# Two dense halves of 64 nodes beside each chunk instead of one: 1536 nodes by dense products and 416 gathered tiles, where 1024 and 548 were

## The chip, the cores and the metric

The kernel runs on one core of a Trainium2 chip. The time is the device time of one execution in microseconds. The core's engines, each with an instruction queue of its own, are TensorE (PE in the rows, with its weight loads as PEld), VectorE (DVE), ScalarE (ACT), GpSimd (POOL) and SyncE (SP). They wait for each other by semaphores. POOL issues the indirect DMAs (gathers of rows), SP the plain ones.

## The reference

A graph with 3125 nodes of 128 features and 103125 edges, sorted by destination, passes through two layers. Cut to what matters:

```python
# first part: three graph convolutions, each
hw = h @ W.T
agg = segment_sum(hw[src] * norm, dst)
h = elu(agg + b) + h
x = layernorm(x + concat(h0, h1, h2, h3) @ lin_w.T + lin_b)
# second part: relational convolution, 8 edge types from 4 bases
W = einsum('rb,bio->rio', w_comp, bases)
msg = x[edge_src] * edge_norm[:, None]
agg = segment_sum(msg, edge_type * N + edge_dst)
out = einsum('rni,rio->no', agg.reshape(R, N, -1), W)
x = layernorm(x + out)
```

The change is in the second part. Since every relation's matrix is a sum of four bases, an edge carries four numbers (its weight times the four entries of `w_comp` for its type), and the kernel needs, for every node and base, the sum of x[src] times that number over the node's edges.

## The kernel before, in words

The first part (to about 563 us) writes the adjacency counts into SBUF, runs three layers as dense products over them, and normalises. In its third layer it also prepares coefficients for the second part. For this, 128 consecutive edges beginning at each pair of nodes of the last 1024 nodes are fetched by POOL (L721), transposed by PE (L1457), copied by ACT (L849) and turned into coefficients by DVE (`windows`, L1104 to L1113, and `relation`, L1086 to L1093), between the third layer's products.

The second part treats the nodes in two ways, at the same time.

**Sparse.** The first 2101 nodes (`SN`) go in 16 full chunks of 128 nodes and a last one of 53. A chunk has 33 tiles of 128 edges (the last has 20): together 548. For each tile POOL gathers 128 rows of x by the edges' sources (L749), DVE builds a moving operand of 4 bases by a window of 48 nodes (`moving`, L1212), and PE multiplies them (`tile`, L1507) into PSUM banks 0 to 2. Tiles go in batches of three (11 in a chunk). Before each batch POOL does one tiny operation (L748) and waits until all but the last four batches before it are used (`AHEAD = 4`). DVE's operands have four buffers.

**Dense.** The last 1024 nodes (`DH = 16` halves of `DN = 64`) need no gather. For each pair of nodes ACT makes a one-hot matrix of its 128 edges' sources within a block of 125 (`onehots`, L872 and L879), DVE a moving operand (`quad`, L1224), and PE multiplies them (`quad`, L1519), four pairs at a time; ACT copies the result into a table (`evict`, L887). Eight of these quads make a half's table. Then 25 products with x itself (`dense`, L1525), one for each block of 125 sources, give the half's sums in bank 5, which ACT copies out (`copy_dense`, L903).

PE issues all of this in one order written out by hand. In chunk c stand its 33 tiles, the 8 quads of half c, one after every fourth tile, and the 25 dense products of half c-1, one after each tile from the fifth on. `finish` (L1535, after tile 14) and `finish_dense` (L1542, after the last tile) multiply the sums by the bases; DVE (`stats`, `stats_dense`, L1242 to L1254) and ACT (`root`, `root_dense`, L895 and L899) then normalise them. A chunk begins with three products by zeros (L1549), which clear the banks once DVE has folded the chunk before (`fold`, L1234 and L1235).

A quad depends on the engines in a ring. PE's quad k waits for ACT's one-hots k, for DVE's operand k, and for ACT's copy of quad k-1, as there is one pair of banks for it. ACT copies quad k and then makes the one-hots k+2; DVE's operand k waits for PE's quad k-2. Each engine takes its work in the order written.

Of the kernel before, what the change touches and what calls it, by code (L numbers as in the profile page):

```python
# [16 lines left out]
def build_program(nc, x, src, dst, etype, eweight, conv_w, conv_b, lin_w, lin_b, bases, w_comp, out):  # L17
    fp32, bf16 = mybir.dt.float32, mybir.dt.bfloat16
    i32, u32 = mybir.dt.int32, mybir.dt.uint32
    ALU = mybir.AluOpType  # L20
# [20 lines left out]
    DH = 16  # L41
    SN = N - DN * DH
    NCHK = -(-SN // P)
# [9 lines left out]
    assert NCHK == DH + 1 and DN == 8 * QD and PAIRS == P * PG  # L53
# [33 lines left out]
    with ctx:  # L87
# [83 lines left out]
        RB = CH * NBLK * 2  # L171
        h_old = [carve(RB * l, N, fp32, 4) for l in range(LAYERS)]
        basesS = carve(12544, NB * D, fp32, 4).rearrange("p (b d) -> p b d", b=NB)
        srcI = carve(14592, TS, u32, 4)
        dl = carve(16800, TS, fp32, 4)
        hiD = carve(19008, PAIRS, fp32, 4)
        nloD = carve(21056, PAIRS, fp32, 4)
        rawD = [carve((48000, 50048, 52096, 56576)[a], PAIRS, dt, 4).rearrange("p (g e) -> p g e", g=PG) for a, dt in enumerate((i32, i32, i32, fp32))]
        rawDf = [carve((48000, 50048, 52096, 56576)[a], PAIRS, fp32, 4).rearrange("p (g e) -> p g e", g=PG) for a in range(4)]
        tyE = carve(RB + 12544, EC, fp32, 4)  # L180
        wE = carve(RB + 16800, EC, fp32, 4)
        linbB = carve(RB + 21056, D, fp32, 4)
        nodeD = carve(RB + 21568, PAIRS, fp32, 4)
        dstD = hiD
        insD = carve(78592, PAIRS, fp32, 4)
        srcHi = carve(80640, PAIRS, fp32, 4)
        coef = carve(2 * RB + 12544, NB * EC, fp32, 4).rearrange("p (b t) -> p b t", b=NB)
        sD = [carve(at, DN * NB * NBLK, fp32, 4).rearrange("p (m n) -> p m n", n=DN) for at in (23104, 78144)]
# [20 lines left out]
        hotD = dinv_all[:, DH * D:DH * D + 8 * BLK].rearrange("p (s i v) -> p s i v", s=2, i=4)  # L209
# [159 lines left out]
        def blocks_of(j):  # L369
            return range(UBT * j, min(NBLK, UBT * (j + 1)))  # L370

# [217 lines left out]
        def _(sp):  # L589
# [41 lines left out]
            sp.dma_start(basesS[:, :, :], bases.rearrange("b i o -> i b o")).then_inc(s_back[0], 16)  # L631
# [3 lines left out]
            for l in range(1, LAYERS):  # L635
                sp.wait_ge(s_h, NCH * l)
                if l == LAYERS - 1:
                    sp.wait_ge(s_wjob, 4)
                sp.dma_start(h_old[l], hT[:, :]).then_inc(s_hs, 16)
            sp.wait_ge(s_agg, A0 + 4)  # L640
            sp.dma_start(xb[0:BLK], x.rearrange("(s p) d -> p s d", p=BLK)).then_inc(s_back[4], 16)

# [9 lines left out]
            with sp.If(covered == 1):  # L652
# [4 lines left out]
                sp.wait_ge(s_y, 1)  # L657
# [102 lines left out]
        def _(act):  # L760
# [104 lines left out]
            with act.If(covered == 1):  # L865
# [39 lines left out]
                def chunk(c, rank, half, following=True):  # L905

                    for k in range(QD):
                        if k == 0 and rank >= 2:
                            act.wait_ge(s_dp, c - 1)
# [689 lines left out]
```

## Time and profile before

| | before |
|---|---|
| median of 3 runs | 1285.64 us (1282.78 to 1286.19) |
| the profiled execution | 1284.98 us |
| its span, first to last instruction | 1283.2 us |
| PE busy | 1102.1 us (86%) |
| DVE busy | 839.1 us (65%) |
| ACT busy | 616.2 us (48%) |
| POOL busy | 620.5 us (48%) |
| mean granted clock of PE | 0.953 |

A row gives a start and a duration. Several instructions of one line in a row are merged, and "x8" counts them; each product of 32-bit floats is two records, so a quad of four products is x8. The bracket at the end is the engine's idle time before the row and what ended it. Durations of matmuls overlap, since they are pipelined and their ends are modelled: what a group costs in a full queue is the distance from its start to the start of the next one.

### The profile page before, as it was taken

Reading aid. Unit: us, or ns where it says so; the run is one execution under the profiler, and the core shown is the slowest. Engines: PE = TensorE matmul, PEld = TensorE weight load, DVE = VectorE, ACT = ScalarE, POOL = GpSimd, SP = SyncE. Lnnn points to the kernel's source line nnn. Section 1 sums busy time; section 2 is a strip of 40 time slices with the busy share of each in tenths; the row PEclk is TensorE's granted clock in tenths of the full one; section 3 lists DMA queues with packets and bytes.
Section 4 is the critical chain, followed back from the end, with each engine's and each line's share of the span. In section 5 each row is a group of like instructions: output and inputs, shape, how many; then the busy total and the mean of one; then the engine's idle time right before and its main releaser. Section 6 shows DMA issues by size and latency. Waiting matters only on the chain.

```text
span 1283.2 us, 22135 instructions
## 1 busy us (share of the span) xinstructions
PE 1102.1 (86%) x7197; PEld 876.3 (68%) x7214; DVE 839.1 (65%) x1950; ACT 616.2 (48%) x1554; POOL 620.5 (48%) x803
## 2 busy tenths in 40 slices
PE   2356898999999999947989998899989989998997
PEld 1245555567445644736888888888878878888886
DVE  3669899995366456665566666657665666566653
ACT  2158888885100300045545555555555555555540
POOL 4233000000410000017777787787777877777774
PEclk9567999999999999978999999999999999999998
DMA  5180000001000101042112222111111111211111
GB/s 142 42 261 1 2 1 1 1 2 51 26 9 1 51 1 51 1 103 59 53 54 55 55 54 55 53 54 52 54 53 54 53 55 54 54 54 52 53 54 40
DMA packets 45728, 61.62 MB, mean 48 GB/s; under 512 B 15787, under 2 KB 33688, under 8 KB 45029
## 3 DMA queue, kind: packets, MB, share of 16 engines
q0 software_dynamic: 18768, 38.73, 11.0%
q1 hardware_dynamic: 26900, 22.10, 6.2%
q8 instruction: 38, 0.62, 0.2%
q14 instruction: 22, 0.17, 0.0%
HBM read 49.09 MB, written 6.89 MB: 44 GB/s over the span
## 4 chain that ended last, share of the span: by engine, by line
POOL 36%; PE 27%; issue 20%; DVE 10%; DMA 3%; ACT 2%; POOLq 1%; DVEq 1%; SPq 0%; ACTq 0%
POOL arena L749 32%; PE ps L1390 19%; DVE arena L1031 6%; POOL arena L748 3%; PE ps L1379 2%; PE ps L1488 2%; PE ps L1507 1%; PE ps L1406 1%; DMA arena<-x_scratch,arena 1%; ACT arena L809 1%; PE ps L1525 1%; DVE arena L1005 1%; DMA dinv_col<-dinv_scratch 1%; ACT arena L807 1%; POOL arena L698 1%
## 5 line engine op out<-in xcount | busy, mean ns | idle before, releaser
L749 POOL DMA_INDIRECT arena<-x_scratch,arena x548 | 520.3, 950 | 139.3 <-issue 127.9
L1390 PE MATMUL ps<-arena,u 125*128 125x480 fp8e5 (+1 forms) x1575 | 361.0, 354 | 0.8 <-ACT arena L809 0.8
L1507 PE MATMUL ps<-hT,arena 128*128 128x192 f32 (+8 forms) x1492 | 297.2, 311 | 64.2 <-DMA arena<-x_scratch,arena 62.3
L1507 PEld LDWEIGHTS ps<-hT,arena 128*128 128x128 f32 x1492 | 234.3, 193 | 116.7 <-issue 48.7
L887 ACT COPY arena<-ps 125x400 f32<-125x400 f32 x256 | 113.5, 495 | 319.2 <-PE ps L1519 307.0
L1224 DVE SCALAR_TENSOR_TENSOR u<-ps,arena 128x200 f32<-128x200 f32 x512 | 182.2, 419 | 128.1 <-PE ps L1519 119.1
L1212 DVE SCALAR_TENSOR_TENSOR hT<-ps,arena 128x192 f32<-128x192 f32 x548 | 191.4, 410 | 89.7 <-PE ps L1507 81.9
L1525 PE MATMUL ps<-arena 125*128 125x256 f32 x800 | 240.5, 384 | 0.0
L1390 PEld LDWEIGHTS ps<-arena,u 125*128 125x128 bf16 x1575 | 151.2, 97 | 104.2 <-ACT arena L809 1.0
L1519 PE MATMUL ps<-u,dinv_all 128*125 128x200 f32 x1024 | 198.5, 337 | 0.0
L1031 DVE TENSOR_TENSOR arena<-arena 128x2048 bf16<-128x2048 bf16 (+2 forms) x158 | 188.7, 1255 | 12.2 <-PE ps L1379 8.6
L1519 PEld LDWEIGHTS ps<-u,dinv_all 128*125 128x125 f32 x1024 | 178.4, 190 | 5.2
L1379 PE MATMUL ps<-arena 128*128 128x125 bf16 x1256 | 149.4, 233 | 36.8 <-DVE arena L1031 34.6
L1379 PEld LDWEIGHTS ps<-arena 128*128 128x128 bf16 x1256 | 107.4, 104 | 89.0 <-DVE arena L1031 52.3
L872 ACT ACTIVATE dinv_all<-arena 128x125 f32<-128x125 f32 x512 | 162.6, 398 | 0.0
L1525 PEld LDWEIGHTS ps<-arena 125*128 125x128 f32 x800 | 140.7, 191 | 0.8
L721 POOL DMA_INDIRECT arena<-in_dst_dram,wpos x4 | 4.3, 1069 | 223.6 <-PE ps L1390 222.7
L807 ACT CAST arena<-ps 128x500 fp8e5<-128x500 f32 x157 | 91.8, 585 | 41.0 <-PE ps L1379 30.0
L809 ACT ACTIVATE arena<-ps,minus 128x500 bf16<-128x500 f32 x157 | 110.2, 702 | 0.0
L824 ACT ACTIVATE work<-work 128x480 f32<-128x480 f32 (+1 forms) x21 | 12.1, 578 | 197.2 <-DVE work L1072 197.2
L879 ACT ACTIVATE dinv_all<-dinv_all,onesf 128x500 f32<-128x500 f32 x128 | 91.1, 712 | 4.2
L1070 DVE TENSOR_TENSOR work<-ps,dinv_all 128x480 f32<-128x480 f32 (+1 forms) x21 | 13.1, 622 | 94.1 <-PE ps L1390 94.1
(169 smaller groups left out, 742.4 us busy)
## 6 DMA issues: line engine op xcount, KB each, us to landing
arena<-x_scratch,arena POOLq DMA_INDIRECT x548, 2.5
arena<-hT SPq DMA_DIRECT2D x3, 1562.5 KB, 7.0
arena<-in_x_dram SPq DMA_DIRECT2D x2, 1562.5 KB
edge_scratch<-arena SPq DMA_DIRECT2D x5, 403.0 KB, 7.7
dinv_all<-dinv_scratch SPq DMA_DIRECT2D x1, 1562.5 KB, 15.4
h_scratch<-hT SPq DMA_DIRECT2D x1, 1562.5 KB, 8.5
x_scratch<-arena SPq DMA_DIRECT2D x6, 250.0 KB
arena<-edge_scratch SPq DMA_DIRECT2D x4, 274.0 KB, 11.5
```

The source lines that it names most:

```text
L749: nc.gpsimd.indirect_dma_start(out=gat[:, j, :], out_offset=None, in_=x1_d, in_offset=bass.IndirectOffsetOnAxis(ap=idxg[:, j:j + 1], axis= ...
L809: nc.scalar.activation(above[k % SLOTS], counts, ACT.Relu, bias=minus7[:, 0:1], accum_out=over[:, k:k + 1]).then_inc(s_adj, 1)
L872: ins = nc.scalar.activation(hotD[:, k % 2, i, :], iota_l[:, :], ACT.Abs, bias=nloD[:, ds(c * (4 * QD) + (4 * k + i), 1)])
L887: ins = nc.scalar.copy(o, ps[0:BLK, 6 + w, 0:2 * NB * CODES].rearrange("p (n m t) -> p m n t", n=2, t=2))
L1031: V.tensor_tensor(hot[pair][a][:, 0:GRP * groups, 0:w, :], iota_v[:, None, 0:w, :].broadcast_to([P, GRP * groups, w, 2]), codes[:, :, None ...
L1212: ins = V.scalar_tensor_tensor(mov[:, q % MS, i, :, :], ps[:, 4:5, 0:WN].broadcast_to([P, NB, WN]), dl[:, ds(c * TPB + (BT * q + i), 1)], ...
L1224: ins = V.scalar_tensor_tensor(movD[:, k % 2, i, :, :], ps[:, 4:5, 0:CODES].broadcast_to([P, NB, CODES]), hiD[:, ds(c * (4 * QD) + (4 * k ...
L1379: last = T.matmul(ps[:, 3 + slot, QW * g:QW * (g + 1)], hot[slot // 2][0][:, GRP * (slot % 2) + g, :, h], hot[slot // 2][1][:, GRP * (slot ...
L1390: return T.matmul(ps[:, agg_bank(l, c), 0:CW[c]], u[0:BLK, s, k, :], region[:, s, 0:CW[c]], start=(first and s == 0 and k == 0), stop=(end ...
L1507: last = T.matmul(o, gat[:, j, :], mov[:, q % MS, j % BT, :, a - LO[j]:b - LO[j]], start=False, stop=False, skip_group_check=True)
L1519: last = T.matmul(ps[0:BLK, 6 + i // 2, at:at + NB * CODES], hotD[:, k % 2, i, :], movD[:, k % 2, i, :, :].rearrange("p b v -> p (b v)"), ...
L1525: last = T.matmul(ps[:, 5, 0:NB * DN].rearrange("p (b n) -> p b n", b=NB), xb[0:BLK, s, :], sD[half][0:BLK].rearrange("p (b v) n -> p b v ...
```

## The change

Each of the now 12 full chunks has two dense halves beside it. The dense nodes are 24 halves (1536 nodes), the sparse ones 1589: 12 chunks of 33 tiles and one of 20, which makes 416 tiles. Gathers still go in batches of three.

```diff
     AHEAD = 4
     GB = [0, 12, 24, TPB]
     DN = 64
-    DH = 16
+    NCHK = 13
+    DH = 2 * (NCHK - 1)
     SN = N - DN * DH
-    NCHK = -(-SN // P)
     LNODES = SN - P * (NCHK - 1)
     LTILES = -(-(LNODES * TPB) // P) + 6
     TS = TPB * (NCHK - 1) + LTILES
-    assert NCHK == DH + 1 and DN == 8 * QD and PAIRS == P * PG
+    QC = 2 * QD
+    assert NCHK == -(-SN // P) and DN == 8 * QD and PAIRS == P * PG
```

In each chunk PE has 16 quads (one at the chunk's head, then one after every second tile) and 50 dense products: the 25 of the chunk before's second half with the tiles 0 to 12, the 25 of its own first half after the tiles 16 to 28, two to a tile. There are two `finish_dense` and one `finish`.

```diff
-                def chunk(c, rank, half, count=TPB):
+                def chunk(c, rank, count=TPB):
+
+                    full = count == TPB
+                    if full:
+                        quad(c, 0, rank == 0)
                     if rank >= 1:
+                        pe.wait_ge(s_se, c * QC)
+                        pe.wait_ge(s_da, c * 2 - 1)
+                        for s in range(4):
+                            dense(s, 1)
                         pe.wait_ge(s_fold, c)
                     for bank in (2, 0, 1):
                         T.matmul(ps[:, bank, 0:NB * P], zeros[:, 0:P], zeros[:, 0:NB * P], start=True, stop=False, skip_group_check=True)
                     for j in range(count):
                         tile(c, j, count)
                         if rank >= 1:
-                            if j == 4:
-                                pe.wait_ge(s_se, c * QD)
-                            for s in ((j - 4,) if count == TPB else (2 * j - 8, 2 * j - 7)):
+                            if j == 1:
+                                if rank >= 2:
+                                    pe.wait_ge(s_dv, c * 2 - 2)
+                                finish_dense(c * 2 - 2)
+                            for s in (2 * j, 2 * j + 1):
+                                if 4 <= s < NBLK:
+                                    dense(s, 1)
+                            if j == 13:
+                                pe.wait_ge(s_dv, c * 2 - 1)
+                                finish(c - 1)
+                            if j == 20:
+                                pe.wait_ge(s_fv, c)
+                                finish_dense(c * 2 - 1)
+                        if full:
+                            if j % 2 == 1 and j < 2 * QC - 1:
+                                quad(c, (j + 1) // 2, rank == 0)
+                            if j == 16:
+                                pe.wait_ge(s_se, c * QC + QD)
+                                if rank >= 1:
+                                    pe.wait_ge(s_da, c * 2)
+                            for s in (2 * j - 32, 2 * j - 31):
                                 if 0 <= s < NBLK:
-                                    dense(s, 1 - half)
-                        if count == TPB and j % 4 == 3 and j // 4 < QD:
-                            quad(c, j // 4, rank == 0)
-                        if j == 14 and rank >= 1:
-                            finish(c - 1, rank)
-                    if rank >= 1:
-                        finish_dense(c - 1)
```

DVE and ACT follow. On DVE, and on ACT, with the places where the two halves are normalised:

```diff
+                    full = count == TPB
                     for q in range(-(-count // BT)):
+                        if q == 0 and full:
+                            quad(c, 0, rank == 0)
                         moving(c, q, rank == 0, min(BT, count - BT * q))
-                        if count == TPB:
-                            for k in range(QD):
-                                if (4 * k + 3) // BT == q:
-                                    quad(c, k, rank == 0)
                         if q == 0 and rank >= 1:
                             indices(c, 1, count)
-                        if q == 1 and rank >= 1:
                             fold(c - 1)
                             indices(c, 2, count)
-                        if q == 2 and rank >= 2:
-                            stats_dense(c - 2)
+                        if full:
+                            for k in range(1, QC):
+                                if (2 * k - 1) // BT == q:
+                                    quad(c, k, rank == 0)
                         if q == 3 and rank >= 1:
+                            stats_dense(c * 2 - 2)
+                        if q == 4 and rank >= 1:
                             dve.wait_ge(s_mu, c * TB + 2)
                             V.tensor_tensor(aggf[:, :, :].rearrange("p b n -> p (b n)"), ps[:, 2, 0:NB * P], acc[:, :], ALU.add).then_inc(s_af, 1)
-                        if q == 5 and rank >= 2:
-                            norm_dense(c - 2, rank == 2)
-                        if q == at_stats and rank >= 1:
-                            if rank == 1:
-                                dve.wait_ge(s_x1r, 48)
+                        if q == 5 and rank >= 1:
+                            norm_dense(c * 2 - 2, rank == 1)
+                        if q == 6 and rank >= 1:
                             stats(c - 1)
-                        if q == at_norm and rank >= 1:
+                        if q == (8 if full else 6) and rank >= 1:
                             norm(c - 1, rank == 1)
                         if q == 7:
                             indices(c + 1, 0, following)
+                        if q == 9 and rank >= 1:
+                            stats_dense(c * 2 - 1)
+                        if q == 10 and rank >= 1:
+                            norm_dense(c * 2 - 1, False)
```

```diff
+                        if k == 0 and not first:
+                            copy_dense(c * 2 - 2)
+                        if k == QD and not first:
+                            copy_dense(c * 2 - 1)
+                        evict(c, k)
+                        if k < QC - 2:
                             onehots(c, k + 2)
                         elif following:
-                            onehots(c + 1, k + 2 - QD)
-                        if k == 0 and rank >= 2:
-                            root_dense(c - 2)
-                        if k == 4 and rank >= 1:
+                            onehots(c + 1, k + 2 - QC)
+                        if k == 3 and not first:
+                            root_dense(c * 2 - 2)
+                        if k == 8 and not first:
                             root(c - 1)
-                        if k == 6 and rank >= 1:
-                            copy_dense(c - 1)
+                        if k == 12 and not first:
+                            root_dense(c * 2 - 1)
```

The loops now take one chunk a turn, where those of PE and ACT took two. The windows of edges are 768 pairs instead of 512: 24 fetches and 24 transposes instead of 16, half of them moved behind the third layer's first column block, into banks in groups of three, and two copies of ACT wait for them there.

```diff
+            def node_windows(turn):
+
+                for a in (2 * turn, 2 * turn + 1):
+                    for g in range(PG):
+                        last = T.transpose(three(a)[:, g // 2, P * (g % 2):P * (g % 2) + P], rawDf[a][:, g, :], ident[:, :])
+                    last.then_inc(s_wjob, 1)
+
+                    node_windows(0)
                 for c in range(NCH):
                     if l == LAYERS - 1 and c == 1:
-                        pe.wait_ge(s_wev, 4)
+                        node_windows(1)
+                        pe.wait_ge(s_wev, 2)
```

SBUF addresses are laid out anew, the coefficients of sparse and dense edges are two tensors, the one-hots lie in `arena` instead of `dinv_all`, and the load of the bases comes later.

How the instructions stand, word for word as they are issued; the bracket names the semaphores waited for.

PE before, middle of a chunk, from one quad (L1519) to the next. L1507 is a tile, L1525 a dense product, "x3" the rest of a quad; the register rows set the value of the wait that follows.

```order
L1513 REGISTER_ALU
L1519 MATMUL ps<-u,dinv_all 125x200 [waits quad_copied,dense_moving_ready,source_onehots_ready]
L1519 MATMUL ps<-u,dinv_all 125x200 x3
L1507 MATMUL ps<-hT,arena 128x4x48
L1525 MATMUL ps<-arena 128x256
L1500 REGISTER_ALU [waits gathered3]
L1507 MATMUL ps<-hT,arena 128x4x48 [waits moving_ready]
L1525 MATMUL ps<-arena 128x256
```

The last two rows come twice more before the next quad: four tiles and four dense products between quads. PE after, the same place, two quads (L1535 now; L1523 is a tile, L1541 a dense product).

```order
L1529 REGISTER_ALU
L1535 MATMUL ps<-u,arena 125x200 [waits quad_copied,dense_moving_ready,source_onehots_ready]
L1535 MATMUL ps<-u,arena 125x200 x3
L1523 MATMUL ps<-hT,arena 128x4x48
L1541 MATMUL ps<-arena 128x256 x2
L1516 REGISTER_ALU [waits gathered3]
L1523 MATMUL ps<-hT,arena 128x4x48 [waits moving_ready]
L1541 MATMUL ps<-arena 128x256 x2
L1529 REGISTER_ALU
L1535 MATMUL ps<-u,arena 125x200 [waits quad_copied,dense_moving_ready,source_onehots_ready]
```

Two tiles and four dense products stand between quads: twice the quads and twice the dense products for each tile.

ACT after, in a chunk, where the first half is normalised (`root_dense`, L904, between the one-hots 5 and the copy of quad 4). L884 ends a set of one-hots, L892 is a copy of a quad.

```order
L884 ACTIVATE arena<-arena,onesf 128x500 [waits distances_ready]
L904 ACTIVATE arena<-arena,epst 64x1 [waits dense_variance]
L892 COPY arena<-ps 125x100x4 [waits quad_built]
```

Before, this square root (L899) stood between the copies of the quads 0 and 1. What it waits for, `dense_variance`, comes from DVE's `stats_dense`, which after the change stands behind DVE's operand 6 (and, for the second half, behind operand 15). DVE after, at that place (L1230 is one of four parts of a quad's operand, L1257 to L1260 are `stats_dense`):

```order
L1228 REGISTER_ALU
L1230 ISA [waits quad_built]
L1230 SCALAR_TENSOR_TENSOR u<-ps,arena 128x200
L1255 ISA
L1257 ISA [waits dense_transformed]
L1257 TENSOR_TENSOR arena<-ps,dinv_all 64x128
L953 REGISTER_ALU
L1258 BN_STATS arena<-arena 64x6 [waits dve_chain]
```

Operand 6's first row waits for PE's quad 4, and the statistics stand behind it; before, they stood behind an operand whose quad PE had long passed.

## Rows read from the trace of the kernel before

**Rows 1.** The page's shares of the chain that ended last, by line.

```profile
POOL arena L749 32%; PE ps L1390 19%; DVE arena L1031 6%; POOL arena L748 3%; PE ps L1379 2%; PE ps L1488 2%; PE ps L1507 1%; PE ps L1406 1%; DMA arena<-x_scratch,arena 1%; ACT arena L809 1%; PE ps L1525 1%; DVE arena L1005 1%; DMA dinv_col<-dinv_scratch 1%; ACT arena L807 1%; POOL arena L698 1%
```

**Rows 2.** The chain of waits within one chunk, 829 to 871 us.

```profile
by line: POOL arena L749 62.8%; issue 33.3%; POOL arena L748 5.5%; POOLq L747 0.6%; POOLq L745 0.5%; POOLq L752 0.2%; POOLq L739 0.1%; POOLq L738 0.1%
```

**Rows 3.** Timeline of POOL: start, duration, line, idle before. One batch.

```profile
838.39 0.96 POOL L749 DMA_INDIRECT arena<-x_scratch,arena  x1 [0.15 <-issue]
839.66 0.95 POOL L749 DMA_INDIRECT arena<-x_scratch,arena  x1 [0.30 <-issue]
...
842.23 0.95 POOL L749 DMA_INDIRECT arena<-x_scratch,arena  x1 [0.15 <-issue]
```

**Rows 4.** Busy time in one chunk: PE, PEld, DVE, ACT, POOL, clock, DMA.

```profile
829.38:871.53 42.15, 38.60 (x223) 34.70 (x223) 27.11 (x85) 22.66 (x60) 33.57 (x44) 1.00 0.19 54
```

**Rows 5.** Waits of PE, 640 to 1240 us: total, times, longest.

```profile
PE ps L1507 <- DMA arena<-x_scratch,arena: 36.9, 40, 1.6
PE ps L1549 <- DVE arena L1235: 10.1, 14, 0.7
```

**Rows 6.** Timeline of PE within one chunk.

```profile
828.95 0.59 PE L1549 MATMUL ps<-arena 128*128 128x512 bf16 x2 [0.72 <-DVE arena L1235]
...
836.77 0.49 PE L1507 MATMUL ps<-hT,arena 128*128 128x192 f32 x2
837.10 0.59 PE L1525 MATMUL ps<-arena 125*128 125x256 f32 x2
837.53 1.52 PE L1519 MATMUL ps<-u,dinv_all 128*125 128x200 f32 x8
838.88 0.49 PE L1507 MATMUL ps<-hT,arena 128*128 128x192 f32 x2
...
845.93 1.05 PE L1535 MATMUL ps<-arena 128*128 128x128 f32 x8
...
865.99 1.58 PE L1507 MATMUL ps<-hT,arena 128*128 128x148 f32 x12
867.40 1.56 PE L1519 MATMUL ps<-u,dinv_all 128*125 128x200 f32 x8
```

**Rows 7.** Timeline of PE in the last chunk, two dense products to a tile.

```profile
1262.86 0.49 PE L1507 MATMUL ps<-hT,arena 128*128 128x192 f32 x2
1263.19 1.03 PE L1525 MATMUL ps<-arena 125*128 125x256 f32 x4
1264.06 0.49 PE L1507 MATMUL ps<-hT,arena 128*128 128x192 f32 x2
```

**Rows 8.** Timeline of ACT around one quad.

```profile
834.16 0.89 ACT L887 COPY arena<-ps 125x400 f32<-125x400 f32 x2 [4.53 <-PE ps L1519]
...
836.85 0.28 ACT L899 ACTIVATE arena<-arena,epst 64x1 f32<-64x1 f32 x1
839.09 0.89 ACT L887 COPY arena<-ps 125x400 f32<-125x400 f32 x2 [1.96 <-PE ps L1519]
```

**Rows 9.** Timeline of DVE: a quad's operand, the statistics, the next operands.

```profile
829.98 1.42 DVE L1224 SCALAR_TENSOR_TENSOR u<-ps,arena 128x200 f32<-128x200 f32 x4
831.31 0.27 DVE L1251 TENSOR_TENSOR arena<-ps,dinv_all 64x128 f32<-64x128 f32 x1
...
831.95 0.17 DVE L1254 BATCH_NORM_AGGREGATE arena<-arena 64x2 f32<-64x6 f32 x1
...
839.23 1.43 DVE L1224 SCALAR_TENSOR_TENSOR u<-ps,arena 128x200 f32<-128x200 f32 x4 [0.95 <-PE ps L1519]
```

**Rows 10.** Timeline of PE: the first tiles of the first chunk.

```profile
579.10 3.89 PE L1507 MATMUL ps<-hT,arena 128*128 128x84 f32 x16 [13.76 <-DMA arena<-x_scratch,arena]
```

**Rows 11.** The whole timeline's end: the last tiles, and the last DMA.

```profile
1272.87 1.14 PE L1507 MATMUL ps<-hT,arena 128*128 128x192 f32 x6
...
1279.88 0.27 SPq L668 DMA_DIRECT2D out_dram<-arena  x1
```

**Rows 12.** Timeline of PE in the third layer: the transposes.

```profile
429.95 1.91 PE L1457 MATMUL ps<-ident,arena 128*128 128x128 f32 x16
```

More of the change, by code:

```diff
@@ L179, in build_program @@
[L179 to L184, printed above, removed]
+        h_old = [carve(at, N, fp32, 4) for at in (0, 18944, 48000)]
+        basesS = carve(94016, NB * D, fp32, 4).rearrange("p (b d) -> p b d", b=NB)
+        srcI = carve(12544, TS, u32, 4)
@@ new lines, in build_program @@
+        dl = carve(14208, TS, fp32, 4)
+        nloD = carve(15872, PAIRS, fp32, 4)
+        hiD = carve(90880, PAIRS, fp32, 4)
+        RAWD = (48000, 51072, 60544, 63616)
+        rawD = [carve(RAWD[a], PAIRS, dt, 4).rearrange("p (g e) -> p g e", g=PG) for a, dt in enumerate((i32, i32, i32, fp32))]
+        rawDf = [carve(RAWD[a], PAIRS, fp32, 4).rearrange("p (g e) -> p g e", g=PG) for a in range(4)]
+        tyE = carve(31456, EC, fp32, 4)
+        wE = carve(36192, EC, fp32, 4)
+        linbB = carve(40928, D, fp32, 4)
@@ L370, in blocks_of, with three @@
             return range(UBT * j, min(NBLK, UBT * (j + 1)))
+        def three(a):
+            bank, n = (1, 1, 5, 5)[a], PAIRS // 3
+            return ps[:, bank:bank + 3, n * (a % 2):n * (a % 2) + n]
         def agg_bank(l, c):
@@ L847, in _ @@
                     for a, o in enumerate((dstD, nloD, tyE[:, DC:EC], wE[:, DC:EC])):
-                        act.wait_ge(s_wjob, a + 1)
-                        nc.scalar.copy(o, ps[:, 1 + a, 0:PAIRS]).then_inc(s_wev, 1)
+                        act.wait_ge(s_wjob, a // 2 * 2 + 2)
+                        nc.scalar.copy(o.rearrange("p (k n) -> p k n", k=3), three(a)).then_inc(s_wev, 1)
                 for c in range(NCH):
@@ L1081, in relation @@
             def relation(r, dense):
-                lo, n, k = (DC, PAIRS, 1) if dense else (0, DC, 2)
-                part = lambda v: v.rearrange("p (k n) -> p k n", k=k)
-                relw = ps[:, 5:5 + k, 0:n // k]
+                lo, n, coef = (DC, PAIRS, coefD) if dense else (0, DC, coefS)
+                part = lambda v: v.rearrange("p (k n) -> p k n", k=2)
+                relw = ps[:, 5:7, 0:n // 2]
                 link(V.scalar_tensor_tensor(relw, part(tyE[:, lo:lo + n]), float(r), part(wE[:, lo:lo + n]), ALU.is_equal, ALU.mult))
@@ L1562, in chunk @@
-                    if rank >= 1:
-                        finish_dense(c - 1)
-                chunk(0, 0, 0)
-                chunk(1, 1, 1)
-                with pe.Fori(1, DH // 2) as i:
-                    chunk(i * 2, 2, 0)
-                    chunk(i * 2 + 1, 2, 1)
-                chunk(NCHK - 1, 2, 0, LTILES)
-                finish(NCHK - 1, 2)
+                            if j == 1:
+                                if rank >= 2:
+                                    pe.wait_ge(s_dv, c * 2 - 2)
+                                finish_dense(c * 2 - 2)
@@ L1571, in _ @@
+                    if not full:
+                        pe.wait_ge(s_fv, c)
+                        finish_dense(c * 2 - 1)
+                chunk(0, 0)
+                chunk(1, 1)
+                with pe.Fori(2, NCHK - 1) as c:
+                    chunk(c, 2)
+                chunk(NCHK - 1, 2, LTILES)
+                pe.wait_ge(s_dv, DH)
+                finish(NCHK - 1)
             with pe.Else():
```

117 lines of the change are left out of this document (50 added, 67 removed).

## The prediction

> **What bounds the kernel now.** I read the chain first. By lines of the page, the gathers of POOL (L749) hold 32% of the chain that ended last [rows 1], more than anything else; asked for one chunk of the second part, the chain holds only POOL: gathers 62.8%, and 33.3% "issue", the gaps between them [rows 2]. POOL's timeline shows why: a batch of three gathers begins at 838.39 and the next at 842.23, so 3.84 us, with no gap longer than 0.30 us [rows 3]. Eleven batches are 42.2 us, and PE's chunk, from one row of zeros to the next, is 42.15 [rows 4]. So in the second part POOL sets the pace. PE is not far behind: it is busy 38.60 of the 42.15 us [rows 4], and what it waits for is the gathered rows (36.9 us in 600) and the fold (10.1 us) [rows 5]. DVE (27.11) and ACT (22.66) have room [rows 4].
>
> A reader who stops at "POOL sets the pace" would price the change at 132 gathers fewer: 132/3 x 3.84 = 169 us saved. That holds only if PE can take what replaces them. So the sum must be made on PE.
>
> **PE's prices**, as distances from one start to the next where its queue is full [rows 6]: a tile inside the chunk 0.33 us (836.77 to 837.10); a dense product 0.43 (to 837.53); a quad 1.35 (to 838.88); a tile whose window crosses the chunk's edge, which takes two products, 1.41/3 = 0.47 (865.99 to 867.40); `finish` 1.05, and I take the same for `finish_dense`, which has as many records; the zeros 0.6. In the last chunk, where two dense products already stand behind a tile, tile and pair take 1.20 us, 0.33 + 2 x 0.43: packing them closer makes none cheaper [rows 7]. By the windows of L1507 (start P*j/TPB - 21, width 48), 12 of the 33 tiles cross the edge (0 to 5, 27 to 32).
>
> Before, one chunk: 21 x 0.33 + 12 x 0.47 = 12.5 for tiles, 25 x 0.43 = 10.8, 8 x 1.35 = 10.8, zeros 0.6, two finishes 2.1: 36.8 us. Waits are 47.0 us in 600 [rows 5], or 3.3 a chunk. That makes 40.1 of 42.15; the missing 2.05 us are small issue gaps at first tiles of batches and at quads, which no row names.
>
> After, one chunk: the same tiles 12.5, 50 x 0.43 = 21.5, 16 x 1.35 = 21.6, zeros 0.6, three finishes 3.15: 59.35, and with the same 2.05 of gaps 61.4 us. POOL still needs 42.2 us for it, so it is hidden from now on, by 19 us a chunk. PE becomes the bound.
>
> **What PE now waits for.** The added quads bring in the ring of PE, ACT and DVE. ACT needs 2.7 us a quad (834.16 to 836.85) and starts 0.2 us after PE's next start (838.88 to 839.09) [rows 8]; 16 quads are 43 us of ACT in 61, fine on average. DVE has 27.1 now; eight more operands of 1.33 (829.98 to 831.31) and one more set of statistics and norm make some 40 [rows 9]. So neither is a bound; only their places matter. With 3.9 us from quad to quad (two tiles, four dense products, the quad, 0.15 of gap), I walk through a chunk:
> - The first square root of a half stands between one-hots 5 and the copy of quad 4, and waits for statistics that stand behind DVE's operand 6, which waits for PE's quad 4. From quad 3's end: quad 4 ends at 3.9, DVE starts 0.35 later (838.88 to 839.23) and needs 1.33 for the operand and 0.81 for the statistics (831.31 to 831.95 + 0.17) [rows 9]: 6.4. The root takes 0.3, the copy of quad 4 0.9 [rows 8]: 7.6. PE is at quad 5 at 6.4 and waits 1.2 us. Queued behind PE's wait are all tiles and dense products; behind ACT's the copy and the next one-hots.
> - The second half's root stands the same way behind operand 15: 1.1 us (a crossing tile more in between).
> - Quad 8 stands only two tiles after quad 7 (0.66), and the copy of 7 takes 0.2 + 0.9: 0.45 us.
> - At the chunk's head, the first dense products wait for ACT's copy of the sum, which stands behind copy 15 and a set of one-hots of an ACT that is late from the second root: 0.65 us.
>
> Together 3.4 us. Before, this root (836.85) stood where its statistics (done at 832.12) were 4.7 us old, and cost nothing [rows 8, 9]. The trace has no such wait, so I bound it: below by 0 (the walk wrong, everything early), above by 16 quads that each wait for a copy's end, 0.3 us each, and doubled gaps, 4.8 + 2 = 6.8 us. I take 3.4, since every term has a row. A chunk is then 64.8 us.
>
> The fold is now covered by a quad and four dense products (3 us against its 0.7): the 0.7 us a chunk that PE waits for it today goes. The waits for gathers go too. Both are inside the sum, which starts from prices, not from 42.15.
>
> **Before the second part.** Eight transposes more, 1.91/16 = 0.12 each [rows 12]: 0.95 us on PE, which is the path there. Longer DVE instructions in the third layer, 768 for 512 columns, lie beside PE's products. Eight more fetches by POOL lie well ahead of their use. In the second part SP stores three results a chunk instead of two; a norm waits for the store one before, a third of a chunk old. The later load of the bases is hidden. I cost those at nothing; if that cover fails it is 1 to 3 us.
>
> **The sum, against the profiled execution.**
> - First tile: 579.1 [rows 10] + 0.95 = 580.0.
> - First chunk: two tiles at the starting rate, 3.89/4 = 0.97 each [rows 10], and a quad at that rate, 2.7: 584.6. Quads 2 to 8 have only two tiles between them, so ACT's 2.7 us sets the pace: 18.9, 603.5. Then 17 tiles (6.45), 25 dense products (10.75), 7 quads (9.45) and 1.1 of gaps: 631.3.
> - Eleven chunks of 64.8: 712.8, to 1344.1.
> - Last chunk: 25 dense 10.75, zeros 0.6, 20 tiles 7.4, two finishes 2.1, gaps 1.3: 22.2, to 1366.3.
> - From the last tile (1272.87 + 3 x 0.33 = 1273.9) to the end of the span, 1283.2 [rows 11], is the same work: 9.3, to 1375.6.
>
> The time of that execution lay 1.8 us over its span, which gives 1377.4, and it lay 0.7 under the median: 1378. That is 92 us or 7% slower.
>
> **The rivals.**
> 1. PE is the bound but the ring costs nothing: 61.4 a chunk, 11 x 3.4 = 37 less, 1341. For it: in the chunks before, PE waits for no copy and no one-hots [rows 5]. Against it: the order of the roots.
> 2. The ring costs at every quad: 68.2 a chunk or a little more, 11 x 3.4 = 37 more and up to 1440. For it: PE has one pair of banks for the quads. Against: 2.3 us lie between quads where a copy needs 1.1.
> 3. POOL loses its pace too. Operands of DVE grow from 8 to 16 quads a chunk; were each gather held until such a group of 1.33 us has ended, a batch were 3.84 + 4.0 = 7.8 us, a chunk 86, and the time about 1378 + 11 x 21 = 1610. Against it stands a gather of 0.95 us (839.66) wholly under a group of DVE (839.23 to 840.66), beside one of 0.96 (838.39) while DVE was mostly idle [rows 3, 9]. The Trainium skill's page "SBUF — State Buffer" has such a rule in its "Summary: rules for kernel authors": when DVE and GpSimd contend for their shared port, "the second one to issue fully blocks until the first finishes". [...]
> 4. Not slower: PE's chunk is shorter than the prices say, since the start distances were read in a queue that gathers pace. To end at 1284 the eleven chunks need 64.8 - 94/11 = 56.3 us each, less than the bare prices (59.35), so all gaps and waits would have to vanish and the prices shrink by 5%. Against: the distances are the same in every chunk and in the last [rows 6, 7].
>
> **How the numbers follow.** My forecast (a wait of 2 to 5 us a chunk, 1360 to 1395) gets 0.60, rival 1 0.17, rival 2 0.18, rival 3 0.02, rival 4 0.03. The range, 1338 to 1422, takes in rival 1 and half of rival 2, and leaves out under 2 in 10. About 0.3% is what a measurement can tell from no change. Only rival 4 is not slower: faster 0.02, within 0.3% 0.01, slower 0.97.
>
> **What would show it.** In the changed kernel the chain within a chunk should be PE's lines, not L749's successor; POOL should have idle time of some 20 us a chunk with its release by PE; a window from one row of zeros to the next should be 62 to 68 us, with PE busy over 90% of it; ACT's one long wait should be at L904 for DVE, twice a chunk, and PE should wait at the quads 5 and 14. The starts of quads and tiles should have the distances above. If chunks take under 60 us, the prices are wrong; if POOL is on the chain, the whole argument is.

## The result, and the profile after

The changed kernel takes 1370.92 us (median of 8 runs, 1368.88 to 1372.52), the kernel before in the same comparison 1283.46 (1281.69 to 1286.19). The ratio is 1.0678, 95% interval 1.0665 to 1.069: 6.8% slower. The prediction said 1378, and slower. The profiled execution took 1370.38 us with a span of 1368.6.

The page of the changed kernel, its chain by engine and by line, the group of its gathers and that of POOL's tiny operation ahead of each batch (busy us, mean ns | idle before them):

```profile
PE 67%; DVE 12%; ACT 8%; issue 7%; DMA 3%; POOL 1%; DVEq 1%; ACTq 1%; SPq 0%; POOLq 0%
PE ps L1399 17%; PE ps L1535 17%; PE ps L1541 17%; PE ps L1523 8%; DVE arena L1036 6%; ACT arena L877 3%; ACT arena L892 2%; PE ps L1557 2%; PE ps L1388 2%; DVE u L1230 2%; PE ps L1504 2%; PE ps L1415 1%; ACT arena L814 1%; PE ps L1550 1%; ACT arena L884 1%
...
L754 POOL DMA_INDIRECT arena<-x_scratch,arena x416 | 394.5, 948 | 131.1 <-issue 122.9
...
L753 POOL TENSOR_TENSOR arena<-epst 128x1 f32<-128x1 f32 x139 | 27.1, 195 | 268.6 <-PE ps L1523 197.1
```

POOL led the chain before with 32% [rows 1]. Now it holds 1%, and in its place stand the quads (L1535), the dense products (L1541) and the tiles (L1523), all of PE. A gather costs what it did, 948 ns; 132 fewer saved nothing, since they left the chain altogether. POOL now waits before its tiny operations for PE's tiles (L1523), 197.1 us in all, or about 16 us a chunk where the prediction had some 20: PE paces POOL.

One chunk, from one row of zeros to the next (the columns are those of [rows 4]: length, then busy time of PE, PEld, DVE, ACT, POOL, then clock):

```profile
827.80:892.11 64.31, 60.90 (x344) 56.04 (x345) 39.20 (x122) 44.72 (x118) 33.42 (x44) 1.00 0.13 36
```

Its length went from 42.15 to 64.31, while the number of full chunks fell from 16 to 12. PE is busy in 95% of it. What PE waits for (total us, times, longest) and what ACT waits for, both from 700 to 1300 us, some 9.3 chunks:

```profile
PE ps L1535 <- ACT arena L892: 25.1, 28, 1.2
PE ps L1541 <- ACT arena L908: 6.2, 18, 0.4
...
ACT arena L892 <- PE ps L1535: 117.9, 84, 3.5
ACT arena L904 <- DVE arena L1260: 62.2, 19, 3.3
```

Nothing is left of [rows 5]: the gathered rows and the fold no longer hold PE up. In their place PE waits for ACT's copy of a quad (L892) three times a chunk and for ACT's copy of the sum (L908) twice. The last row names the cause, ACT's root of a half (L904), which waits 3.3 us for DVE's statistics twice a chunk. All three engines at that place, PE first, then ACT, then DVE:

```profile
842.22 1.52 PE L1535 MATMUL ps<-u,arena 128*125 128x200 f32 x8
...
845.10 1.03 PE L1541 MATMUL ps<-arena 125*128 125x256 f32 x4
847.30 1.59 PE L1535 MATMUL ps<-u,arena 128*125 128x200 f32 x8 [1.18 <-ACT arena L892]
...
857.03 1.59 PE L1535 MATMUL ps<-u,arena 128*125 128x200 f32 x8 [0.42 <-ACT arena L892]
...
846.10 0.29 ACT L904 ACTIVATE arena<-arena,epst 64x1 f32<-64x1 f32 x1 [3.28 <-DVE arena L1260]
846.30 0.85 ACT L892 COPY arena<-ps 125x400 f32<-125x400 f32 x2
...
843.92 1.43 DVE L1230 SCALAR_TENSOR_TENSOR u<-ps,arena 128x200 f32<-128x200 f32 x4 [2.31 <-PE ps L1535]
845.26 0.27 DVE L1257 TENSOR_TENSOR arena<-ps,dinv_all 64x128 f32<-64x128 f32 x1
...
845.90 0.17 DVE L1260 BATCH_NORM_AGGREGATE arena<-arena 64x2 f32<-64x6 f32 x1
```

Read it as a relay. PE's quad 4 (842.22) ends at 843.6; DVE then makes operand 6 (843.92) and only behind it the statistics, done at 846.07; ACT takes the root (846.10) and only behind it the copy of quad 4 (846.30), done at 847.15; PE may start quad 5 at 847.30, and waited 1.18 us by the bracket. (The two dense products from 845.10 need 0.87 us, so the queue stood still from 845.97 on, 1.33 us. The profile counts idle time from the modelled end of the record before, 846.12, which is 0.16 us past the point where a next product could have started.)

The end of the program: the last DMA of SP is issued here.

```profile
1365.22 0.28 SPq L673 DMA_DIRECT2D out_dram<-arena  x1
```

### The profile page after: what moved, and what is told of

It is laid out like the page before. It is cut to its first block, busy times and chain, and to the rows that moved or that the text cites. A ratio compares the mean times of both kernels' runs of the same rounds, so it can differ in the third digit from the quotient of the medians.

```text
span 1368.6 us, 24127 instructions
## 1 busy us (share of the span) xinstructions
PE 1211.6 (89%) x7781; PEld 989.6 (72%) x7794; DVE 884.5 (65%) x2074; ACT 789.9 (58%) x2014; POOL 494.3 (36%) x635
## 4 chain that ended last, share of the span: by engine, by line
PE 67%; DVE 12%; ACT 8%; issue 7%; DMA 3%; POOL 1%; DVEq 1%; ACTq 1%; SPq 0%; POOLq 0%
PE ps L1399 17%; PE ps L1535 17%; PE ps L1541 17%; PE ps L1523 8%; DVE arena L1036 6%; ACT arena L877 3%; ACT arena L892 2%; PE ps L1557 2%; PE ps L1388 2%; DVE u L1230 2%; PE ps L1504 2%; PE ps L1415 1%; ACT arena L814 1%; PE ps L1550 1%; ACT arena L884 1%
## 5 line engine op out<-in xcount | busy, mean ns | idle before, releaser
L1230 DVE SCALAR_TENSOR_TENSOR u<-ps,arena 128x200 f32<-128x200 f32 x768 | 273.5, 419 | 260.5 <-PE ps L1535 260.4
L754 POOL DMA_INDIRECT arena<-x_scratch,arena x416 | 394.5, 948 | 131.1 <-issue 122.9
L1535 PE MATMUL ps<-u,arena 128*125 128x200 f32 x1536 | 299.0, 338 | 41.4 <-ACT arena L892 31.0
L1541 PE MATMUL ps<-arena 125*128 125x256 f32 x1200 | 312.6, 382 | 7.7 <-ACT arena L908 7.6
L1535 PEld LDWEIGHTS ps<-u,arena 128*125 128x125 f32 x1536 | 260.5, 189 | 55.4 <-issue 53.0
L892 ACT COPY arena<-ps 125x400 f32<-125x400 f32 x384 | 168.9, 491 | 160.0 <-PE ps L1535 159.0
L877 ACT ACTIVATE arena<-arena 128x125 f32<-128x125 f32 x768 | 244.0, 398 | 0.0
L1541 PEld LDWEIGHTS ps<-arena 125*128 125x128 f32 x1200 | 216.2, 190 | 32.2 <-issue 8.5
L1523 PE MATMUL ps<-hT,arena 128*128 128x192 f32 (+3 forms) x1132 | 214.4, 301 | 9.4 <-DMA arena<-x_scratch,arena 9.4
L1523 PEld LDWEIGHTS ps<-hT,arena 128*128 128x128 f32 x1132 | 185.4, 192 | 23.9 <-DMA arena<-x_scratch,arena 9.9
L1218 DVE SCALAR_TENSOR_TENSOR hT<-ps,arena 128x192 f32<-128x192 f32 x416 | 147.0, 409 | 8.4 <-PE ps L1523 4.0
L884 ACT ACTIVATE arena<-arena,onesf 128x500 f32<-128x500 f32 x192 | 136.7, 712 | 6.2
L753 POOL TENSOR_TENSOR arena<-epst 128x1 f32<-128x1 f32 x139 | 27.1, 195 | 268.6 <-PE ps L1523 197.1
```

The costliest lines, as they stand in the source:

```text
L754: nc.gpsimd.indirect_dma_start(out=gat[:, j, :], out_offset=None, in_=x1_d, in_offset=bass.IndirectOffsetOnAxis(ap=idxg[:, j:j + 1], axis= ...
L877: ins = nc.scalar.activation(hotD[:, k % 2, i, :], iota_l[:, :], ACT.Abs, bias=nloD[:, ds(c * (4 * QC) + (4 * k + i), 1)])
L884: nc.scalar.activation(hq, hq, ACT.Relu, bias=onesf[:, 0:1], scale=-1.0).then_inc(s_ho, 1)
L892: ins = nc.scalar.copy(o, ps[0:BLK, 6 + w, 0:2 * NB * CODES].rearrange("p (n m t) -> p m n t", n=2, t=2))
L1218: ins = V.scalar_tensor_tensor(mov[:, q % MS, i, :, :], ps[:, 4:5, 0:WN].broadcast_to([P, NB, WN]), dl[:, ds(c * TPB + (BT * q + i), 1)], ...
L1230: ins = V.scalar_tensor_tensor(movD[:, k % 2, i, :, :], ps[:, 4:5, 0:CODES].broadcast_to([P, NB, CODES]), hiD[:, ds(c * (4 * QC) + (4 * k ...
```

## The experiments

Ratios are against runs of the kernel before on the same chip; "period" is the distance of two rows of zeros of PE.

**1 and 2: is it the place of the roots, and what is left when the listed waits are gone?** The first moves the two roots of the halves behind one more quad.

```diff
-                        if k == 3 and not first:
+                        if k == 4 and not first:
                             root_dense(c * 2 - 2)
-                        if k == 12 and not first:
+                        if k == 13 and not first:
                             root_dense(c * 2 - 1)
```

> The changed kernel, with ACT's two square roots of the dense halves one place later (after the one-hots 6 and 15 instead of 5 and 14), so that DVE's statistics are there when ACT asks. Theory of the prediction (PE is the bound at 59.4 us of work a chunk, and two of its waits come from these roots): PE's waits of 1.1 and 1.2 us before the quads 5 and 14 go, and a chunk falls from 64.3 to 62.1 us; 11 chunks, about 25 us less than the changed kernel: 1346 us, ratio to the kernel before 1.049. Rival (the waits only stand where they are because PE's ring with ACT has a rate of its own): they come back at other quads, and the time stays at 1371, ratio 1.068.

Measured: 1344.80 us (1343.59 to 1345.38), ratio 1.0457 (1.044 to 1.0475), period 61.69. The second adds to it that ACT copies the first half's sum ahead of the one-hots behind quad 15, and that `finish` stands at tile 15:

```diff
-                        if k == 0 and not first:
-                            copy_dense(c * 2 - 2)
                         evict(c, k)
+                        if k == QC - 1:
+                            copy_dense(c * 2)
...
-                            if j == 13:
+                            if j == 15:
```

> The roots as in the run before; besides, ACT copies the first half's sum right behind the copy of quad 15, ahead of the next one-hots, and PE's product of the chunk's sum by the bases stands after tile 15 instead of 13, between the quads 7 and 8. Theory: the waits at the chunk's head (0.44 us) and at the quads 7 to 8 and after (0.42 and 0.24) go too, so a chunk has no wait left: 64.3 - 3.35 = 61.0 us, 37 us less than the changed kernel, 1334 us, ratio 1.039. That would still be slower than the kernel before by 50 us, since PE's work alone is 59.4 us a chunk. Rival (the ring has a rate of its own): over 1350 us.

Measured: 1329.39 us (1328.74 to 1330.02), ratio 1.0339 (1.0322 to 1.0357), period 60.32. PE's waits from 700 to 1200 us in the first run:

```profile
PE ps L1541 <- ACT arena L908: 5.5, 16, 0.4
PE ps L1535 <- ACT arena L892: 3.3, 8, 0.4
```

In the second run this view is empty, and this is its chunk:

```profile
756.31:816.63 60.32, 60.23 (x344) 56.04 (x345) 39.20 (x123) 44.86 (x118) 33.52 (x45) 1.00 0.15 38
```

So the order of ACT's and PE's instructions around the roots and the copy of the sum was worth 4.0 us a chunk, some 41 us in all. With every listed wait gone, PE's chunk is 60.32 us, busy to 99.9%, and the kernel is still 3.4% slower than before. The rest of the loss is PE's work, but for some half a microsecond a chunk. An empty view does not mean that nothing waits, as it lists idle times from 0.15 us on, counted behind the modelled end. Two places in this chunk:

```profile
780.32 0.49 PE L1522 MATMUL ps<-hT,arena 128*128 128x192 f32 x2
780.79 1.59 PE L1534 MATMUL ps<-u,arena 128*125 128x200 f32 x8
...
785.11 0.49 PE L1522 MATMUL ps<-hT,arena 128*128 128x192 f32 x2
785.63 1.10 PE L1540 MATMUL ps<-arena 125*128 125x256 f32 x4
```

A tile costs 0.33 us in a full queue; here the next instruction starts 0.47 and 0.52 us after it, and its group takes 1.59 and 1.10 us for the usual 1.52 and 1.03, as behind a named wait. With 0.22 us before the zeros, these places make 0.55 us a chunk.

**3: does POOL still count after the change?** The third tile of each batch uses the rows gathered for the second, so a third of the gathers is left out.

```diff
                         for j in range(GB[g], min(count, GB[g + 1])):
...
+                            if j % BT == 2:
+                                continue
```

> The changed kernel with two gathers in each batch of three instead of three; the third tile multiplies the second one's rows, which leaves a third of the edges' rows out of the result. POOL's work falls by a third, PE's, DVE's and ACT's stays. Theory (POOL is hidden since the change): within 3 us of the changed kernel, 1371 us, chunks of 64.3 us. Rival (gathers still hold PE in places): 10 us or more less.

Measured: 1371.53 us (2 runs), ratio 1.0668, period 64.30. A third of POOL's work taken out changed nothing: POOL is covered.

**4: the same edit on the kernel before.** It shows what PE alone needs there.

> The kernel before with two gathers in each batch of three instead of three; the third tile multiplies the second one's rows, which leaves a third of the edges' rows out of the result. Theory (POOL sets the pace of 42.15 us a chunk, PE is next at 38.9): a chunk falls to PE's 38.9 us, not to two thirds; 16 x 3.3 = 53 us less, about 1231 us, ratio 0.959. Rival (PE was the bound all along, waits for gathers are small slack): 1284 us. Rival (PE has no work near that of POOL): 28 us a chunk, 1060 us.

Measured: 1201.61 us (2 runs), ratio 0.9347 (0.9328 to 0.9365). The expected direction, but 29 us more than expected. The chunk, and PE's waits from 640 to 1150 us:

```profile
684.94:722.38 37.44, 36.72 (x222) 34.96 (x223) 26.93 (x84) 22.65 (x60) 23.06 (x34) 1.00 0.17 42
...
PE ps L1551 <- DVE arena L1237: 10.1, 14, 0.7
```

37.44 us is the prediction's bare price of 36.8 us plus 0.7 for the fold, to 0.1 us. What the prediction had added on top, "2.05 us of small issue gaps", is no cost of PE's own: it went with the late rows. Compared start by start with the chunk of the kernel before that begins at 828.95, the 4.7 us that went are 2.75 us of named waits for gathered rows, 1.1 us of waiting too short for a bracket or covered by the modelled end of the product before, and 0.8 us because the first product behind such a stop takes 0.10 us longer. In the kernel before, at the first tile of a batch (851.22):

```profile
850.27 0.49 PE L1507 MATMUL ps<-hT,arena 128*128 128x192 f32 x2
850.60 0.59 PE L1525 MATMUL ps<-arena 125*128 125x256 f32 x2
851.22 0.59 PE L1507 MATMUL ps<-hT,arena 128*128 128x192 f32 x2
851.65 0.60 PE L1525 MATMUL ps<-arena 125*128 125x256 f32 x2
```

The product before this tile takes 0.62 us for 0.43, the tile 0.43 for 0.33, and no row has a bracket: 0.29 us at one batch. PE's slack in the kernel before was 42.15 - 37.44 = 4.7 us a chunk, not the 3.3 that this run was expected to give back. Of the 29 us missed, 22 are the 15 later chunks (37.44 for 38.9).

**5: half of the dense products left out of the changed kernel.**

```diff
                 def dense(s, half):
+                    if s % 2:
+                        return
```

> The changed kernel with every second product of xb with a table of node pairs left out (12 of the 25 of each half, so 24 a chunk; part of the sums is therefore not computed). Nothing else moves: quads, copies, one-hots, gathers as they are. Theory (TensorE's own work sets the chunk of 64.3 us): 24 x 0.43 = 10.3 us go from it. Part is given back at the two roots, since the way from quad 4 over DVE's statistics and ACT's root to the copy keeps its 6.6 to 7.6 us while PE arrives at quad 5 a microsecond earlier: some 2 us a chunk. Chunk 56 us (55 to 57.5), time about 1270 us (1258 to 1290), ratio to before 0.99. Rival A (the ring of PE, ACT and DVE has a rate of its own near 4 us a quad, whatever stands between): chunk stays near 64, time 1365. Rival B (nothing is given back): chunk 54.0, time 1248.

Measured: 1294.88 us (2 runs), ratio 1.0069 (1.0049 to 1.0089). Both rivals fall, but the theory's 1270 is missed too, by 25 us. The chunks take 57.4 or 59.05 us, but for the first and the last, and 57.95 in the mean of eleven against the 56 expected. The two waits at the roots came out at 2.05 and 1.94 us, and with the three small ones they are 5.1 a chunk; 60.32 - 10.3 + 5.1 makes 55.1. What is missing is in these two rows of PE and the window from the first of them (1.43 us is the same distance from quad to tile in the changed kernel, 847.30 to 848.73):

```profile
708.14 2.71 PE L1535 MATMUL ps<-u,arena 128*125 128x200 f32 x8 [2.05 <-ACT arena L892]
710.65 0.84 PE L1523 MATMUL ps<-hT,arena 128*128 128x192 f32 x2
...
708.14:712.00 3.86, 3.86 (x12) 3.73 (x13) 0.96 (x3) 2.84 (x9) 0.94 (x1) 0.56 0.12 34
```

Behind a wait of 2.05 us PE's granted clock was 0.56 over the next 3.86 us, most of them thus at 1.2 instead of 2.4 GHz. Quad, tile and one dense product took 3.86 us instead of 1.43 + 0.33 + 0.43 = 2.19 for the same instructions: 1.7 us on top of the wait. From 640 to 1240 us this stood behind 14 of the 20 waits of 1.90 to 2.05 us; behind the other six the quad took 1.59 us, as at 940.93, and why is open. Chunks of 57.4 us have one such stretch, chunks of 59.05 two. In the changed kernel, whose longest wait is 1.18 us, it did not happen:

```profile
847.30:852.00 4.70, 4.70 (x26) 4.49 (x27) 2.92 (x8) 4.39 (x12) 1.94 (x3) 1.00 0.11 28
```

With one or two of them, 55.1 becomes 56.8 or 58.5: the step between the two lengths is right, and 0.6 us is left unexplained. Of the 25 us missed, 21 are these chunks (11 x 1.95); the first zeros stood 2.75 us later (574.40 for 571.65), which is scatter of the preparation.

**6 and 7: how much can be laid on PE before it counts?** In the kernel before, 7 or 23 of the 25 dense products of a half are issued twice.

```diff
                             for s in ((j - 4,) if count == TPB else (2 * j - 8, 2 * j - 7)):
                                 if 0 <= s < NBLK:
                                     dense(s, 1 - half)
+                                    if s >= NBLK - 1 - 7 and s < NBLK - 1:
+                                        dense(s, 1 - half)
```

> The kernel before with the last 7 of the 25 products of a half but one (s = 17 to 23) each issued twice (the sum then counts these blocks twice): 7 x 0.43 = 3.0 us more of TensorE's work in a chunk of 42.15 us. Theory (TensorE's bare chunk is 36.8 us plus 0.7 for the fold, as the run with fewer gathers showed with 37.44, and the rest of 42.15 is waiting for gathers): 40.5 us, still hidden under POOL's 42.15; time 1283 to 1287, ratio 1.000 +- 0.003. Rival (the 2.05 us of issue gaps of the prediction are real): 42.15 - 1.9 + 3.0 + a little = 42.6 us, time 1290 to 1293, ratio 1.005.

> The kernel before with 23 of the 25 products of a half (s = 1 to 23) each issued twice (the sum counts them twice): 23 x 0.43 = 9.9 us more of TensorE's work a chunk. Theory: 37.44 + 9.9 = 47.3 us a chunk instead of 42.15, 15 chunks x 5.2 + 9.9 in the last = 88 us, time about 1373 (1362 to 1384), ratio 1.068. The kernel before then has the changed kernel's size of time with its old order: what sets the time changes from POOL to TensorE at about 11 products more. Rival (real gaps of 2.05 us beside it): 49.4 a chunk, time about 1404.

Measured with 7: 1288.69 us (8 runs), ratio 1.0021 (1.001 to 1.0032). Measured with 23: 1374.12 us (2 runs), ratio 1.0685 (1.0663 to 1.0706), 1 us from what was expected. PE's waits with 7 more, 700 to 1200 us, and the chunk with 23 more:

```profile
PE ps L1549 <- DVE arena L1235: 8.6, 12, 0.7
PE ps L1507 <- DMA arena<-x_scratch,arena: 5.3, 12, 1.4
```

```profile
718.11:765.49 47.38, 46.66 (x268) 43.72 (x269) 27.09 (x84) 22.66 (x60) 33.55 (x45) 1.00 0.19 49
```

3.0 us more work a chunk left the period at 42.18 us (14 chunks, 663.18 to 1253.64; in the kernel before 42.17, 660.22 to 1250.54), where the rival with real gaps asked for 42.6, and used up most of the waits for gathers (5.3 us where [rows 5] has 36.9 in a stretch 1.2 times as long). The time lies 1.7 us above the range expected, and the 2.1 us between the medians are more than "no change": the traces show 0.1 us in these 14 chunks and 0.6 in the last one (from its zeros to the end of the span 33.26 us for 32.66). What else the two profiled executions differ by lies before the second chunk, where nothing was added, so the rest is not placed. 9.9 us more made the chunk 37.44 + 9.9 = 47.3, as measured. So the chunk is the longer of POOL's 42.15 us and PE's bare sum, and PE's 36.8 us of prices hold in this kernel at both loads at which PE is the bound (4 and 7).

**8: a version on that rule.** If both engines should be full, a half must be larger, not a second one added. One half of 80 nodes stands beside each chunk instead of 64: a quad behind every third tile.

```diff
-    DN = 64
-    DH = 16
+    DN = 80
+    DH = 15
...
-    QD = 8
+    QD = 10
...
-                        if count == TPB and j % 4 == 3 and j // 4 < QD:
-                            quad(c, j // 4, rank == 0)
+                        if count == TPB and j % 3 == 2 and j // 3 < QD:
+                            quad(c, j // 3, rank == 0)
```

> The order of the kernel before (one dense half beside each chunk), with halves of 80 nodes instead of 64 and 15 of them: 1200 nodes dense, 15 full chunks and a last one of 5 nodes, in which 20 tiles are still issued; a quad behind every third tile, so 10 a chunk; the root, the copy of the sum and the tables of pairs are placed to fit. POOL's chunk stays 42.15 us. TensorE's bare chunk: tiles 12.5, 10 quads 13.5, 25 products of 320 columns at 0.53 (0.33 for 192 and 0.43 for 256 columns, so 0.1 for 64 more) 13.3, zeros 0.6, two finishes 2.1, fold 0.7: 42.7 us. Theory (the chunk is the longer of POOL's 42.15 and TensorE's bare sum, a few tenths more where both are full): 43 us in 14 chunks. Against the kernel before: one chunk less -42.15, 14 x 0.85 = +12, the last chunk's products +2.5, preparation +1.5: 26 us less, time about 1259 (1250 to 1270), ratio 0.980. Rival A (two engines that are both full cost each other a wait at every batch): 45 us a chunk, time about 1288, nothing gained. Rival B (a product of 320 columns costs no more than one of 256): POOL's 42.15 stays, time 1247.

Measured: 1257.01 us (5 runs, 1256.05 to 1259.12), ratio 0.9788 (0.9774 to 0.9801). It beats both kernels, by 2.1% (2.0 to 2.3) and 8.3%. The 1200 dense nodes leave 15 full chunks where 16 were: one chunk of 42.15 us less, and the others 0.8 us longer. Its chunk, two of PE's rows, from which a product of 320 columns costs 0.54 us, and PE's only listed wait from 640 to 1150 us:

```profile
665.77:708.75 42.98, 41.95 (x238) 37.63 (x239) 29.56 (x91) 28.24 (x73) 34.33 (x45) 1.00 0.20 56
...
673.19 0.70 PE L1530 MATMUL ps<-arena 125*128 125x320 f32 x2
673.73 0.49 PE L1512 MATMUL ps<-hT,arena 128*128 128x192 f32 x2
...
PE ps L1554 <- DVE arena L1237: 12.2, 12, 1.0
```

The period of 42.98 us was expected as 43, and the prices with 0.54 for such a product add up to 42.9. PE is the bound by 0.8 us, POOL is nearly full, and PE lists no wait for gathered rows. Rival A, 45 us a chunk, is out. The wait for the fold grew from 0.7 to 1.0 us; what PE alone would need here was not measured.

## Why the prediction was right, and where it was off

- **POOL set the pace, and its saving is not the gain.** Shown by 3 and 4: a third of the gathers less is worth 6.5% before and nothing after.
- **PE's prices.** The bare chunk was summed to 59.35 us; 2 measured 60.32 with no wait listed. By distances between starts in that chunk, the quads take 22.03 us for 21.6, the dense products 22.10 for 21.5, the tiles 12.84 for 12.5, the three finishes 2.92 for 3.15 and the zeros 0.43 for 0.6, which is the whole 0.97. Of it 0.55 us are the short waits shown there; the rest is mostly that the first product behind a stop, a `finish_dense` or a crossing tile takes 0.07 to 0.10 us longer. For the kernel before the sum was right to 0.1 us (4).
- **The gaps, 2.05 us a chunk: the step that failed.** It was what was left over in the chunk before after prices and named waits, and was carried into the changed kernel as if PE's own. Experiment 4 shows that it was the unlisted part of PE's waiting for POOL. After the change 64.31 - 59.35 - 3.35 = 1.6 us stood beside the sum, of which 1.0 is what 2 still has and the rest came and went with the listed waits (61.0 beside 3.35 us of them, 60.6 beside 1.1, 60.32 beside none). Near in size, but wrong in kind: that it came so near is luck.
- **The waits, 3.4 us a chunk.** Measured in one chunk (827.80 to 892.11): 1.18 at quad 5 (said 1.2), 1.07 at quad 14 (1.1), 0.42 at quad 8 (0.45), 0.44 and 0.24 at the two copies of sums (0.65 at the head, the other not foreseen), together 3.35. That they came from the order of the roots was shown by 1: 2.6 us a chunk went when the roots moved by one quad. Rivals 1 and 2 fall with that: the ring did cost something, and only at these places.
- **The fold's 0.7 us** went, as said; no such row is left.
- **Rival 3, POOL held by DVE,** did not happen. POOL's busy time for the 33 gathers of a chunk is 33.42 us beside DVE's 39.20, and was 33.57 beside 27.11 [rows 4]. From 640 us on, 67 gathers lie wholly under DVE's operands (L1218 and L1230) and 63 beside no instruction of DVE; both kinds take 0.95 us in the mean. One of the first kind:

```profile
859.36 1.42 DVE L1230 SCALAR_TENSOR_TENSOR u<-ps,arena 128x200 f32<-128x200 f32 x4
...
859.58 0.94 POOL L754 DMA_INDIRECT arena<-x_scratch,arena  x1 [0.30 <-issue]
```

The rule that the prediction names here, of the Trainium skill's page "SBUF — State Buffer", section "Summary: rules for kernel authors", has a condition: DVE is in a 2-port perf mode, or has two SBUF inputs while the GpSimd instruction reads SBUF. These operands read one tensor from PSUM and one from SBUF, which is not the second case, and the trace shows no blocking. No run here tried operands with both tensors in SBUF.
- **The sum.** The prediction lay 7.0 us above the span. First tile 581.65 for 580.0: +1.65 (it scatters: the kernel before has 579.10, and the runs of 6 and 7 with the same preparation 581.69 and 583.08, so the 0.95 us for the transposes could not be told). First chunk, 581.65 to 631.07: 49.4 for 51.3, -1.9; its first quads came every 2.67 us, as the 2.7 of ACT had it. Eleven chunks, to 1338.16: 707.1 for 712.8, -5.7. Last chunk, to 1359.35: 21.2 for 22.2, -1.0. Tail 9.25 for 9.3. The three minus signs are mostly the gap term, which was priced at 2.05 us a chunk, 1.1 in the first and 1.3 in the last.

The forecast of a loss did not hang on the failed term: with no gap and no wait at all, eleven chunks of 59.35 us still end at some 1315 us.

## What to carry to other kernels

When work moves from the engine that bounds to a second one, sum the second engine's chunk from distances between instruction starts; the new chunk is the longer of the two sums, plus waits that can be found by walking the relay of the engines once around the places where a dependent small step (here a root) sits in an in-order queue. What is left over of a chunk after prices and named waits is not to be carried over as a cost of its own. It may be the unlisted part of the waits: lighten the other engine once, and see whether it goes, or look for rows whose next start comes later than their price. And look for the size at which both engines are full: here one half of 80 beside each chunk wins 2.1%, two of 64 lose 6.8%.

## What the runs showed of the hardware

- A wait of PE of 1.90 to 2.05 us, in a stretch where it was otherwise busy, was followed in 14 of 20 cases by a slower granted clock (0.56 over 3.86 us in the one shown), which cost 1.7 us more than the wait itself (run 5). Two waits of 1.80 us (680.45 and 1260.45) had a slower clock behind them too; waits up to 1.2 us had none.
- PE, with no wait listed, held 99.9% busy at a clock of 1.00 for 500 us (run 2), and a product's time went with its columns: 0.33 us for 192, 0.43 for 256, 0.54 for 320.
- A stop of PE costs more than its bracket: at 847.30 the queue stood 1.33 us where 1.18 is listed, and the first product behind a stop took 0.07 to 0.10 us longer (a tile 0.43 for 0.33 us at 851.22 of the kernel before). Stops under some 0.3 us are not listed at all.
- A gather of POOL took 0.95 us in the mean wholly under DVE's operands (one tensor from PSUM, one from SBUF) and beside an idle DVE alike.
- Two engines that were both near full (PE 41.95 and POOL, whose batches fill 42.15, in 42.98 us) came within 0.1 us a chunk of the sum of PE's prices (run 8).
